# Expert logits taken from the transposed input plus the gated attention, and other shifts of work around the routing

## What was changed

The normalization commutes with the gate product up to a factor per row that leaves the order of the experts alone, if the gate weights are centred. So the logits are taken from x transposed (a new input, loaded tile by tile) plus the gated attention, which exists transposed before it is turned back; GpSimd sums the two. The factor (`rstd1`) is applied to the difference of the top two logits. The value weights and the bias are scaled by the gate once, so that VectorE finishes a tile with one addition. The last two tiles' order of work is rewritten, and the last codes wait for the first load of rows. Cut to its core:

```diff
 sync:
+            sp.dma_start(xt[:], xtin[0]).then_inc(S["xt_in"], 16)
+            def load_xt(t):
+                sp.wait_ge(S["lgp_done"], t)
+                sp.dma_start(xt[:], xtin[t]).then_inc(S["xt_in"], 16)
...
+                if c == 12:
+                    sp.wait_ge(S["rows_clear"], 16 * E)
+                    sp.dma_start(zero[:], xtin[NT - 1]).then_inc(S["xt_last"], 16)
+                if c % 4 == 0 and c >= 12:
+                    load_xt((c - 8) // 4)
+            load_xt(NT - 2)
...
             load_rows(0, main_rows(0))
+            load_rows(1, main_rows(1))
             sp.wait_ge(S["codes_out"], 16 * TOPK * NT)
             load_codes(0, main_rows(0))
-            load_rows(1, main_rows(1))
 gpsimd:
-            def finish_tile(t):
-                pool.wait_ge(S["x2_aggr"], t + 1)
-                nc.gpsimd.tensor_copy(x_sb[:, t * L:(t + 1) * L], att[:])
-                nc.gpsimd.tensor_copy(mv2[:, t, :], pair2[:]).then_inc(S["x1_kept"], 1)
+            def add_bias(t):
+                pool.wait_ge(S["gbv_done"], 1)
+                pool.wait_ge(S["xn_done"], t + 1)
+                nc.gpsimd.tensor_scalar(x_sb[:, t * L:(t + 1) * L], x_sb[:, t * L:(t + 1) * L], gbv[:, 0:1], None,
+                                        ALU.add).then_inc(S["xp_done"], 1)
+            def add_turned(t):
+                pool.wait_ge(S["xt_in"], 16 * (t + 1))
+                pool.wait_ge(S["norm_done"], 4 * t + 4)
+                nc.gpsimd.tensor_tensor(xt[:], xt[:], on[:, t % 2].rearrange("p k m -> p (k m)"),
+                                        ALU.add).then_inc(S["sum_done"], 1)
...
-            for k in range(NT - 1):
-                finish_tile(k)
-                if k < NT - 2:
-                    inverse_root(k)
-                    layernorm_out(k)
+            add_bias(0)
+            add_bias(1)
+            add_turned(0)
+            for k in range(NT - 2):
+                inverse_root(k)
+                layernorm_out(k)
...
-                if k >= 2:
-                    place(k - 2)
-                    send_rows(k - 2)
-                if 1 <= k < NT - 2:
-                    choose(k - 1)
-                if k == 4:
-                    send_codes(0)
-                if k == 5:
-                    send_codes(1)
+                choose(k)
+                if k >= 1:
+                    place(k - 1)
+                    send_rows(k - 1)
+                add_bias(k + 2)
+                add_turned(k + 1)
+                if k >= 4:
+                    send_codes(k - 4)
             place(NT - 3)
             send_rows(NT - 3)
             for n in (1, 2):
                 pool.wait_ge(S["pos_done"], n)
+                pool.wait_ge(S["xn2_done"], NT - 2 + n)
                 send_rows(NT - 3 + n)
+            pool.wait_ge(S["xg_in"], 16)
             send_codes(2)
 vector, step c:
-                    V.tensor_scalar(att[:], ps_t, bv_sb, gt[:, 0:1], ALU.add, ALU.mult)
-                    if tile >= 1:
-                        V.tensor_copy(xnT[:], ps_turn).then_inc(S["xnT_done"], 1)
+                    reach(dve, "xp_done", 2, p, tile + 1)
+                    x1 = x_sb[:, tile * L:(tile + 1) * L]
+                    V.tensor_tensor(x1, x1, ps_t, ALU.add).then_inc(S["x1_done"], 1)
...
-                    V.tensor_tensor(att[:], x_tile(p, tile, x_sb), att[:], ALU.add).then_inc(S["x1_done"], 1)
...
+                if c == -2:
+                    dve.wait_ge(S["gates_done"], 1)
+                    V.tensor_scalar(wv_sb, wv_sb, gt[:, 0:1], None, ALU.mult).then_inc(S["wv_done"], 1)
+                    V.tensor_scalar(gbv[:], bv_sb, gt[:, 0:1], None, ALU.mult).then_inc(S["gbv_done"], 1)
+                if c == 4:
+                    centre_gate()      # gc = gate - its column means, from a product of gate with -0.5
 vector, last tile:
             V.tensor_scalar(std1[:, t:], mv2[:, t:, 1], EPS, None, ALU.add).then_inc(S["xn_eps"], 1)
-            deviations(4, t, NT)
-            V.tensor_scalar(cx_sb[:, t * L:], x_sb[:, t * L:], mv2[:, t, 0:1], rstd1[:, t:], ...)
-            top_two(six)
-            add_picks(six)
-            place(six, ps_rank_six)
             dve.wait_ge(S["lgp_done"], NT)
             ... (logits copied, top two, picks)
             add_picks(t)
+            deviations(4, t, NT)
+            V.tensor_scalar(cx_sb[:, t * L:], x_sb[:, t * L:], mv2[:, t, 0:1], rstd1[:, t:], ...)
+            place(t, ps_rank_last)
             differ(2)
-            place(t, ps_rank_last)
 tensor:
-            def turn_x(t, out):                       # transposes the normalized tile
+            def logits(t, out):
+                pe.wait_ge(S["gatec_done"], 2)
+                pe.wait_ge(S["sum_done"], t + 1)
+                for k in range(2):
+                    ins = mm(out, lhsT=xt[:, k * P:(k + 1) * P], rhs=gc[:, k, :], start=(k == 0), stop=(k == 1))
+            def logits_last(part, out):               # part 0: x turned, part 1: the attention turned
+                for k in range(2):
+                    turned = zero[:, k * P:(k + 1) * P] if part == 0 else on[:, 1, k, :]
+                    ins = mm(out, lhsT=turned, rhs=gc[:, k, :], start=(part + k == 0), stop=(part + k == 2))
...
-                routed = (c - 11) // 4 if c % 4 == 3 and c >= 11 else None
+                routed = (c - 7) // 4 if c % 4 == 3 and c >= 7 else None
...
+            logits_last(0, ps_lg_last)
             pe.wait_ge(S["norm_done"], NU)
             ... (the last tile turned back)
+            logits_last(1, ps_lg_last).then_inc(S["lgp_done"], 1)
...
-            keep_busy(14)
+            keep_busy(12)
```

More of the change, by code:

```diff
@@ L87, in const_values, with build @@
     return values
-def build(nc, head, consts, xin, ctx, wts, slots, out):
+def build(nc, head, consts, xin, xtin, ctx, wts, slots, out):
     stack = ExitStack()
@@ L126, in build @@
         on = sb("on", [P, 2, 2, P])
-        att = sb("att", [P, L])
+        gbv = sb("gbv", [P, 1])
         st6 = sb("st6", [P, NT, 6])
@@ L130, in build @@
         mv2 = sb("mv2", [P, NT, 2])
-        pair2 = sb("pair2", [P, 2])
         std1 = sb("std1", [P, NT])
         rstd1 = sb("rstd1", [P, NT])
-        xnT = sb("xnT", [P, L])
+        xt = sb("xt", [P, L])
         newton = sb("newton", [P, 4])
@@ L153, in build @@
         cgl = sb("cgl", [P, 3, 2], I32)
+        most = sb("most", [P, 1], I32)
         es = work_a[:].rearrange("p (s h k q) -> p s h k q", s=2, h=4, k=2)
@@ L174, in build @@
         gate_sb = c_of("gate").rearrange("p (k e) -> p k e", k=2)
+        gc = c_of("before")[:, 0:2 * E].rearrange("p (k e) -> p k e", k=2)
         bank = [stack.enter_context(nc.psum_tensor(f"bank{i}", [P, 512], F32)) for i in range(2)]
@@ L210, in build @@
                  "xn_done cxr_done proj_done lo_done stacks_done s_done s3_done max_done mxh_done mx_done mT_done "
-                 "q2_done st_done exp_done v_done vt_done pv_done o_done oT_done rec_done norm_done aT_done att_done x1_done "
-                 "x2_stat x2_aggr x1_kept xn2_done acc_in "
-                 "rT_done xnT_done lgp_done lgr_done top_done idx_done pick_done pool_route dve_route diff_done ediff_done picks_done "
+                 "q2_done st_done exp_done v_done vt_done pv_done o_done oT_done rec_done norm_done aT_done x1_done "
+                 "x2_stat x2_aggr xn2_done acc_in half_set gbv_done wv_done sum_done xp_done xt_in xt_last gsum_done gsum_kept gatec_done "
+                 "lgp_done lgr_done top_done idx_done pick_done pool_route dve_route diff_done ediff_done picks_done "
                  "rank_done pos_done code_ready "
@@ L326, in keep_x1 @@
             def keep_x1(t):
[L328 to L331, removed]
+                sp.wait_ge(S["x1_done"], t + 1)
                 sp.dma_start(acc_dram[t * P:(t + 1) * P, :], x_sb[:, t * L:(t + 1) * L]).then_inc(S["acc_in"], 16)
+            def load_xt(t):
+                sp.wait_ge(S["lgp_done"], t)
+                sp.dma_start(xt[:], xtin[t]).then_inc(S["xt_in"], 16)
             for c in range(NU):
@@ L389, in prepare_rest @@
             def prepare_rest():
+                sp.wait_ge(S["zero_set"], 2)
                 for e in range(E):
@@ L410, in _ @@
             nc.gpsimd.memset(work_b[:], 1.0).then_inc(S["ones_set"], 1)
-            nc.gpsimd.memset(pair2[:], 0.0).then_inc(S["x1_kept"], 1)
-            nc.gpsimd.memset(newton[:, 3:4], -0.5)
+            nc.gpsimd.memset(newton[:, 3:4], -0.5).then_inc(S["half_set"], 1)
             turns = [0]
@@ L421, in link @@
                 pool.wait_ge(S["pool_route"], turns[0])
-            def finish_tile(t):
-                pool.wait_ge(S["x2_aggr"], t + 1)
-                nc.gpsimd.tensor_copy(x_sb[:, t * L:(t + 1) * L], att[:])
-                nc.gpsimd.tensor_copy(mv2[:, t, :], pair2[:]).then_inc(S["x1_kept"], 1)
+            def add_bias(t):
[8 more added lines that the diff above has]
+                                        ALU.add).then_inc(S["sum_done"], 1)
```

(112 more changed lines are left out.)

9 lines of the change are left out of this document (removed).

## The computation

```python
x = x + tanh(g_xattn) * xattn(layernorm(x), ctx)      # 8 heads of 8, 16 batches of 64 channels x 256
x = x + tanh(g_ffn) * ffn(layernorm(x))

def ffn(x):                                           # 1024 tokens of 256
    scores = x @ gate_w.T                             # 8 experts
    top_w, top_idx = top_k(scores, 2)
    top_w = softmax(top_w)
    combine = zeros((T, E)).at[arange(T)[:, None], top_idx].add(top_w)
    for e in range(E):
        h = silu(x @ w1[e].T) * (x @ w3[e].T)         # 704 wide
        y = y + combine[:, e:e+1] * (h @ w2[e].T)
```

## Baseline

| what | value |
|---|---|
| time, median of 3 runs | 354.59 us (353.79 to 355.61) |
| the profiled execution | 354.31 us, span 352.5 us |
| TensorE (matmul) busy | 321.1 us, 91% of the span |
| VectorE busy | 202.0 us, 57% |
| ScalarE busy | 144.3 us, 41% |
| GpSimd busy | 107.1 us, 30% |
| from 40 to 80 us (attention) | TensorE 39.74, VectorE 34.45, ScalarE 28.98, GpSimd 4.12 us; granted clock 1.00 |
| from 190 to 200 us (between the stages) | TensorE 7.93, VectorE 4.70, GpSimd 7.50 us; granted clock 0.52 |
| from 200 us to the end (experts) | TensorE 143.78, VectorE 43.75, GpSimd 44.10 us; granted clock 0.99 |

### Profiler output for the unedited kernel

One profiled execution on the slowest core, in us unless ns is written; L12 is line 12 of the kernel. 1 busy time (PEld: TensorE's weight loads), 2 busy tenths in 40 slices (PEclk: granted clock), 3 DMA queues, 4 the chain that ended last, 5 costly groups with the idle time before them and its releaser, 6 DMA issues. The chain is left out here.

```text
span 352.5 us, 6856 instructions
## 1 busy us (share of the span) xinstructions
PE 321.1 (91%) x2460; PEld 256.0 (73%) x2460; DVE 202.0 (57%) x573; ACT 144.3 (41%) x270; POOL 107.1 (30%) x173
## 2 busy tenths in 40 slices
PE   2558999999999999999975989999999999999991
PEld 2347787778878877886753868888888888888870
DVE  4758879888989888898846214232323242424230
ACT  2417777777767667676564111111111111111100
POOL 6010000401206143172667740604040413131522
PEclk9859999999999999999997699999999999999998
DMA  7465767754445455430028302313131313130611
GB/s 228 125 213 163 219 196 219 202 153 128 139 151 148 139 169 179 120 116 20 28 35 335 80 20 69 35 34 34 35 34 35 34 35 36 36 35 2 152 34 34
DMA packets 25928, 37.00 MB, mean 105 GB/s; under 512 B 6960, under 2 KB 21010, under 8 KB 25872
## 3 DMA queue, kind: packets, MB, share of 16 engines
q1 hardware_dynamic: 22000, 31.80, 30.8%
q0 software_dynamic: 3888, 4.70, 7.8%
HBM read 24.48 MB, written 9.00 MB: 95 GB/s over the span
## 5 line engine op out<-in xcount | busy, mean ns | idle before, releaser
L757 DVE TENSOR_REDUCE mraw<-bank 128x2 f32<-128x512 f32 x128 | 83.9, 672 | 7.8 <-PE bank L1050 7.3
L1050 PE MATMUL bank<-kz,qs 128*128 128x256 f32 x256 | 59.8, 329 | 9.4 <-DMA kz<-ks 5.8
L620 ACT ACTIVATE work_a<-ps_st 128x1024 f32<-128x1024 f32 x64 | 63.0, 1025 | 4.4 <-PE ps_st L1059 4.4
L527 POOL DMA_INDIRECT acc_dram<-work_a,cg x21 | 31.2, 1485 | 90.1 <-DVE work_a L1000 58.7
L1050 PEld LDWEIGHTS bank<-kz,qs 128*128 128x128 f32 x256 | 40.9, 195 | 18.8 <-issue 4.2
L1249 PE MATMUL ps_st<-work_a,w_sb 128*128 128x288 f32 x192 | 50.5, 406 | 0.0
L1249 PEld LDWEIGHTS ps_st<-work_a,w_sb 128*128 128x128 f32 x192 | 36.6, 190 | 10.0
L1249 PE MATMUL bank<-work_a,w_sb 128*128 128x288 f32 x160 | 42.8, 407 | 0.0
L1059 PE MATMUL ps_st<-q,kz 128*128 128x256 f32 x256 | 37.8, 290 | 0.0
L1249 PEld LDWEIGHTS bank<-work_a,w_sb 128*128 128x128 f32 x160 | 30.4, 190 | 8.3 <-DVE work_a L977 0.4
L1066 PE MATMUL ps_x<-work_a,work_b 128*32 128x256 f32 x496 | 35.9, 388 | 0.0
(11 more groups left out here) (168 smaller groups left out, 476.6 us busy)
## 6 DMA issues: line engine op xcount, KB each, us to landing
w_sb<-in_wts SPq DMA_DIRECT2D x28, 544.0 KB
kz<-ks SPq DMA_DIRECT2D x128, 32.0 KB, 2.2
xs_dram<-zero SPq DMA_DIRECT2D x8, 288.0 KB, 3.4
work_a<-xs_dram SPq DMA_DIRECT2D x8, 288.0 KB, 3.1
w_sb<-in_wts SPq DMA_DIRECT2D x1, 2176.0 KB, 11.4
acc_dram<-x_sb SPq DMA_DIRECT2D x8, 128.0 KB, 3.8
x_sb<-in_xin SPq DMA_DIRECT2D x1, 896.0 KB, 6.4
cx_sb<-in_ctx SPq DMA_DIRECT2D x1, 896.0 KB, 5.8
```

The source lines that it names most:

```text
L527: nc.gpsimd.indirect_dma_start(out=acc_dram, out_offset=bass.IndirectOffsetOnAxis(ap=cg[0:many, m, 0:1], axis=0), in_=ys[0:many, m, :], in ...
L620: nc.scalar.activation(es[:, c % 2, 2 * pair:2 * pair + 2, :, :].rearrange("p h k q -> p (h k q)"), ps_st[:, 2 * pair:2 * pair + 2, :].rea ...
L757: V.tensor_reduce(mraw[:, v % 2, h, :], turn_bank(v, h)[:].rearrange("p (k f) -> p k f", k=2), AX, ALU.max).then_inc(S["max_done"], 1)
L1050: ins = mm(turn_bank(v, h)[:, qc * L:(qc + 1) * L], lhsT=qs[:, v % 4, qc * P:(qc + 1) * P], rhs=kz[:, v % 4, h, :], start=True, stop=True)
```

## On the chip

Run time went down by 1.7%.

The changed kernel takes 347.94 us (median of 4 runs, 347.54 to 348.32) against 354.19 us for the kernel before on the same chip (4 runs, 353.46 to 355.61). The ratio is 0.9825, 95% interval [0.9807, 0.9843]: 6.25 us faster. The profiled executions have spans of 352.5 and 346.3 us, a difference of 6.2 us, so the traces can account for nearly all of it.

What follows compares the result with a forecast made beforehand. The passage from attention to first expert and the attention steps, where TensorE and VectorE wait for each other, were taken to set the time: 354.6 - 5.1 - 4.2 + 1.2 = 346.5 us, 8 in 10 between 342.5 and 350.5.

Steps and rivals of the forecast that it cites:

- the places of the last tile would come 3.5 us earlier: Passage from attention to first expert: logits need only the attention itself, so the last tile's places come some 3.5 us earlier.
- the load of rows would shrink by 1.6 us: Passage: with the last codes held back, the load falls from 4.90 to about 3.3 us, 1.6 us more.
- the codes then arrive late at no cost: First expert: the held codes arrive late but are wanted only after its first products; no cost was counted.
- the attention steps would give 0.6 us a tile over seven tiles: Attention steps: the copy, the transpose and the next step's addition go, gaining 0.6 us a tile, 4.2 us in all.
- The 0.66 us read as TensorE's wait: Steps that turn a tile: TensorE stood 0.66 us until VectorE drained the attention and copied the transposed rows.
- the start would lose 1.2 us: Start: VectorE waits for the gate's tanh in an early step, about 1.2 us lost, besides small extra loads.
- GpSimd might deliver the sums too late: Attention steps, strongest slower case: TensorE waits 2 us in each of seven tiles, some 359 us; chance of slower 0.06.
- the terms of the passage: From attention to first expert: places 3.5 us earlier and load 1.6 us shorter, together 5.1 us.

## Review

### Why the prediction came out as it did

The prediction was 346.5 us, with 342.5 to 350.5 as its range and 0.88 for faster; 347.94 us was measured, 6.25 us faster where 8.1 had been forecast from the kernel's 354.6. The direction and the main place were right; the terms were not all of the right size.

The main cause of the gain is the passage from the attention's end to the first expert, which went from 18.65 to 12.59 us: the last tile's places came 4.03 us earlier and the first load of rows was 2.0 us shorter. The other stretches together add up to about nothing (-0.1 us).

- That the places of the last tile would come 3.5 us earlier, because the logits need only the attention: right in kind, and 4.03 us in size (8.07 to 4.04 us). With the logits alone put back behind the normalization, 2.11 us of it were gone; the other 1.92 us, by subtraction, came with the transpose, the copy and the seventh tile's choice that no longer stand ahead.
- That the load of rows would shrink by 1.6 us with the last codes held back: it was 4.95 and is 2.93 us, 2.0 us. With the hold alone taken out of the changed kernel the load took 4.87 us again, and with the hold alone put into the kernel before the time fell by 1.63 us.
- That the codes then arrive late at no cost: this step failed. The first expert needed 18.16 instead of 17.46 us, because a bank of its products could not be freed until the codes had been read back at 213.17 us. With the codes not held and TensorE kept busy it was 17.46 us. The margin was narrow: with the hold alone put into the kernel before, and with an addition put back on VectorE in the changed kernel, the last scatter of codes landed over 1 us sooner after its start and the first expert also took 17.46 us.
- That the attention steps would give 0.6 us a tile over seven tiles, 4.2 us: this term was mis-sized most. They gave 1.96 us. Only five steps of seven show the gain in full, 0.36 to 0.47 us each: the first tile's step had neither the transposes nor the copy before the change (5.06 us, then 5.08), and the seventh's lies at the attention's end and gave 0.23 us. The 0.66 us read as TensorE's wait is the idle time of its weight loads, which run ahead; the products themselves came 0.26 us closer together, and 0.22 us came from the transposes that fell away. VectorE lost 0.95 us in these steps and gained 0.42, but with a copy of 0.41 us put back four of five of the steps stayed within 0.11 us, so most of that had been slack. The addition taken out of the step behind it brought nothing: put back, it left that step within 0.01 us. And the logits now run from the first tile on one tile earlier, which lengthened one early step from 5.29 to 5.73 us.
- That the start would lose 1.2 us while VectorE waits for the gate's tanh: there was no such wait. The tanh ended at 17.11 us and VectorE came to it at 19.35. The start lost 0.63 us in this profile, where the first unit's identity product began at 26.52 instead of 25.89 us and TensorE waited 4.28 instead of 3.65 us for keys spread by a DMA. In all six kernels with the change it began at 26.25 to 26.65 us, and in the two without it at 25.86 and 25.89, so the loss is of the change. The DMAs that spread these keys were issued from 17.64 us in both, so they landed later; the added load of x transposed, the one new transfer ahead of them, may be the reason, which was not tested.
- That GpSimd might deliver the sums too late, the way to a slower kernel: it did not happen. The last of these sums ended at 178.19 us and the logits that need it began at 181.59, and the trace names no wait of TensorE for GpSimd. The price put on this way was also added up wrongly: by the prediction's own terms 2 us in each of seven tiles gives 354.6 + 14 - 5.1 = 363.5 us, not 359.

By sizes: the terms of the passage were forecast at 5.1 us and measured 6.06, the codes' price of 0.70 was missing, the attention steps fell short by 2.2 us, the end of the attention cost 0.45 us that the sum did not have, and the start cost 0.6 us less than feared. The two errors of the passage nearly cancel, and so that 347.94 us came out this near the forecast is in part luck; the attention steps are what made the forecast too low.

### What to carry to other kernels

Between two long stages, a chain of short steps gave its whole time back here: look there first for work that the next step doesn't need, and move it behind. A read that everything waits for should not share the DMA engines with traffic that is wanted later, but what is held back needs its own deadline checked down to the wait that consumes it. And idle time of the weight loads isn't idle time of the products: take the distance between the starts of two groups of products as the length of a step.

### What the runs showed of the hardware

The cost of a longer load was not the load alone. With the codes not held, a pause of 2.65 us on TensorE was followed by 3 us at a granted clock of 0.50, the 1.2 GHz level, and products of 1.24 us took 1.60 us; six more filling products brought 1.00 back and shortened the passage by 1.0 us in the profile. The clock fell as well in the pause of 2.26 us before the last logits with the logits put back behind the normalization: it was 0.50 from 188 to 190 us, and the same four products took 1.02 us instead of 0.51.

VectorE's smallest operations were stretched beside GpSimd's. With an addition put back on VectorE in the step behind the turn, a 128x2 operation with two inputs in SBUF took 0.77 us instead of 0.16 and ended 0.06 us after GpSimd's bias addition, and a 128x8 cast took 0.55 us instead of 0.18 and ended with GpSimd's instruction for a scatter; together they took 0.98 us longer, and the step they stand in grew by 0.96 us. The Trainium skill, page "SBUF — State Buffer", section "Who interferes with whom", says that a VectorE instruction with two SBUF inputs contends with a GpSimd instruction that reads SBUF, because its second input comes through the read interface that the two share. The end of the 128x2 operation agrees; but another 128x2 operation with both inputs in SBUF, just ahead of it, took 0.15 us while the same bias addition ran, and for the cast with its one input no cause is shown. In the profile of the changed kernel the 128x2 operation took 0.16 us, the one ahead of it 0.53 us, and the step 5.18 us, so which operations meet, and whether the step pays, depended on the phase of the two engines.
